# ScalarE order of the first layer: the exponents of the last four heads ahead of the third fill

**Profile.** One profiled execution on the slowest core, in us unless ns is written; L12 is line 12 of the kernel. 1 busy time (PEld: TensorE's weight loads), 2 busy tenths in 40 slices (PEclk: granted clock), 3 DMA queues, 4 the chain that ended last, 5 costly groups with the idle time before them and its releaser, 6 DMA issues. The chain is left out here.

```text
span 5075.7 us, 63190 instructions
## 1 busy us (share of the span) xinstructions
PE 4196.8 (83%) x19160; PEld 2929.9 (58%) x19160; DVE 2840.4 (56%) x5096; ACT 1699.1 (33%) x2714; POOL 927.1 (18%) x1049
## 2 busy tenths in 40 slices
PE   2799899889989989899767877778771399999998
PEld 1566666656666666666445554455541277777776
DVE  5566666666676666666344444444446455555553
ACT  1444444443444444444221111111110144444443
POOL 3122222222222222222100000000001122222221
PEclk8899999999999999999878887788875699999999
DMA  8222222222222222222110111110111155555553
GB/s 304 88 94 83 89 84 90 87 80 95 86 89 81 97 85 83 94 87 82 57 41 36 42 39 43 49 42 33 39 45 47 55 152 152 152 151 151 151 152 79
DMA packets 162308, 454.90 MB, mean 90 GB/s; under 512 B 21752, under 2 KB 24136, under 8 KB 161568
## 3 DMA queue, kind: packets, MB, share of 16 engines
q1 hardware_dynamic: 143536, 401.94, 23.4%
q0 software_dynamic: 18416, 48.55, 4.6%
HBM read 371.48 MB, written 79.44 MB: 89 GB/s over the span
## 5 line engine op out<-in xcount | busy, mean ns | idle before, releaser
L970 DVE TENSOR_TENSOR es<-es,gm 128x512 f32<-128x512 f32 x256 | 250.4, 983 | 475.6 <-ACT es L803 475.4
L596 PE MATMUL ring<-xnh,wt 128*128 128x512 f32 x1152 | 499.0, 433 | 17.8 <-ACT xnh L743 6.5
L597 PE MATMUL ring<-xnl,wt 128*128 128x512 f32 x1152 | 470.4, 408 | 0.0
L598 PE MATMUL ring<-xnh,wt 128*128 128x512 f32 x1152 | 469.4, 407 | 0.0
L706 PE MATMUL ring<-wcf,yb 128*128 128x512 f32 x1024 | 460.1, 602 | 0.0
L932 DVE SCALAR_TENSOR_TENSOR cv<-raw,cw,cv 128x512 f32<-128x512 f32 x432 | 352.2, 815 | 99.3 <-ACT cv L779 73.9
L1857 ACT CAST wdh<-wdr 128x1024 fp32r<-128x1024 f32 x176 | 184.2, 1048 | 471.2 <-PE psD L1842 289.1
L706 PEld LDWEIGHTS ring<-wcf,yb 128*128 128x128 f32 x1024 | 191.6, 192 | 217.3 <-issue 217.3
L1927 DVE TENSOR_TENSOR wdl<-wdr,wdh 128x1024 fp32r<-128x1024 f32 x176 | 215.3, 1225 | 177.8 <-ACT wdh L1857 177.8
L596 PEld LDWEIGHTS ring<-xnh,wt 128*128 128x128 f32 x1152 | 230.3, 200 | 136.8 <-issue 53.1
L1955 DVE TENSOR_TENSOR al<-av,ah 128x512 fp32r<-128x512 f32 (+1 forms) x176 | 121.8, 692 | 325.6 <-ACT ah L1874 325.6
(11 more groups left out here) (308 smaller groups left out, 8349.3 us busy)
## 6 DMA issues: line engine op xcount, KB each, us to landing
wt<-win_split SPq DMA_DIRECT2D x288, 512.0 KB, 3.3
wdr<-in_w_down SPq DMA_DIRECT2D x176, 512.0 KB, 3.6
wur<-in_w_up SPq DMA_DIRECT2D x32, 682.5 KB, 5.0
rows<-xrow SPq DMA_DIRECT2D x64, 272.0 KB, 2.1
gx<-in_x_ch SPq DMA_DIRECT2D x8, 2048.0 KB, 14.1
xc<-in_x_ch SPq DMA_DIRECT2D x16, 1024.0 KB, 5.3
xres<-in_x_tok SPq DMA_DIRECT2D x64, 256.0 KB, 3.5
tokens<-xres SPq DMA_DIRECT2D x64, 256.0 KB, 2.1
```

Of the source, the lines that this page charges most:

```text
L596: nc.tensor.matmul(out[:, :], wt[:, s, 0, q], xnh[:, i, :], start=(i == 0), stop=False)
L597: nc.tensor.matmul(out[:, :], wt[:, s, 0, q], xnl[:, i, :], start=False, stop=False)
L598: mm = nc.tensor.matmul(out[:, :], wt[:, s, 1, q], xnh[:, i, :], start=False, stop=(i == KC - 1))
```

**Old kernel.**

| | before |
|---|---|
| median of 3 runs | 5074.79 us (5074.06 to 5077.03) |
| profiled execution | 5077.55 us |
| its span | 5075.7 us |
| TensorE busy over the span | 4196.8 us (83%) |
| DVE | 2840.4 us (56%) |
| ACT | 1699.1 us (33%) |
| POOL | 927.1 us (18%) |
| mean granted TensorE clock | 0.902 |

**Computes.**

```python
xn = layernorm(groupnorm(x)) * ln_w + ln_b
zxbcdt = einsum('blc,dc->bld', xn, in_proj_w)      # z (1024), xBC (1152), dt (16)
xBC = silu(causal_conv4(xBC) + conv1d_b)           # xh (16 heads x 64), B (64), C (64)
dt = softplus(dt + dt_bias); A = -exp(A_log)
h = h * exp(dt * A) + dt * x_t B_t                 # per head, per token
y = h C_t + D * x_t
y = y * silu(z); y = y * rsqrt(mean(y*y) + EPS) * rms_w
c = relu(batchnorm(conv1x1(y @ out_proj_w.T)))
x = x + c
```

**Change tried.** Only ACT's list and its table of fills change. The entry a3 (Relu and Exp of the last four heads) moves ahead of F3. A new fill F6, used in chunk 0 alone, keeps n0 and n1 ahead of a3, where they stood in F3 before. z3 and z4 stay in F3 and so come after a3. In F4 of chunk 0, n2 and n3 go ahead of z5. In chunk 2, F3 (cs x4 h3) comes after a3; chunks 1 and 3 have nothing in ACT's F3.

ACT's order in chunk 0, from F2 on: before z2, a2, n0, n1, z3, z4, a3, z5, n2, n3, z6, z7; after z2, a2, n0, n1, a3, z3, z4, n2, n3, z5, z6, z7.

```diff
-        ACT_ORDER = "e0 e1 a0 F0 Osq bd F1 a1 F2 a2 F3 a3 F4 F5".split()
-        ACT_FILL = {(0, "F1"): "z0 z1", (0, "F2"): "z2", (0, "F3"): "n0 n1 z3 z4", (0, "F4"): "z5 n2 n3 z6", (0, "F5"): "z7",
+        ACT_ORDER = "e0 e1 a0 F0 Osq bd F1 a1 F2 a2 F6 a3 F3 F4 F5".split()
+        ACT_FILL = {(0, "F1"): "z0 z1", (0, "F2"): "z2", (0, "F6"): "n0 n1", (0, "F3"): "z3 z4", (0, "F4"): "n2 n3 z5 z6", (0, "F5"): "z7",
                     (1, "F2"): "b0 b1 b2 b3", (1, "F4"): "dt x0", (1, "F5"): "x1",
                     (2, "F0"): "h0", (2, "F1"): "x2 h1 p1", (2, "F2"): "x3 h2", (2, "F3"): "cs x4 h3", (2, "F4"): "x5 h4", (2, "F5"): "we x6",
                     (3, "F0"): "h5", (3, "F1"): "x7 h6", (3, "F2"): "x8 h7", (3, "F4"): "xe"}
```

**Predicted.** TensorE was taken to bound the kernel, by its waits, chiefly st's for o2, and the lower clock behind them. 54.0 + 26.6 + 14.9 = 95.5 us off 5074.8 gave 4979.3 us (72%), range 4965 to 5008.

**Effect.** New time over old: 0.982, so faster.

The changed kernel takes 4982.17 us (median of 4 runs, 4976.5 to 4988.08) against 5074.43 us for the kernel before in the runs beside it. The ratio is 0.982, with a 95% interval of 0.980 to 0.984: 92 us faster, where 95.5 were forecast. The profiled execution has a span of 4982.4 us.

What follows compares the result with a forecast made beforehand.

Steps and rivals of the forecast that it cites:

- (a): Chunk 0: with the exponents ahead of tanh of z3 and z4, st no longer waits for o2 in 15 places; 54.0 us.
- R3: Rival, chunk 0: another wait replaces that of st; if half stays and the lower clock with it, 5033 us; 6%.
- R4: Rival: nothing moves, because something other than their place held the exponents; 5075 us; 2%.
- (b): TensorE from st of chunk 0 to dx of the next chunk: the clock stays up, 13.09 us per slot; 26.6 us.
- (c): Chunk 2: exponents ahead of cs, x4 and h3 let m3 and o1 come sooner, shortening yo's wait in chunk 3; 14.9 us.
- The value of 18.8 us: Chunk 2's gain if POOL's power were 0.3 us shorter than in chunk 3, without the rule on shared SBUF interfaces.
- R2: Rival: only one of two places works; in chunk 2 the later cs, x4 and h3 eat the gain; 4994 us; 8%.
- the balance of the clock: Falls of TensorE's clock behind yo: 6 in 16 slots kept in the sum; nine more, 14.4 us, only in the range.
- R1: Rival: the low clock stays, coming behind yo's wait for ce; the 26.6 us are lost, 5006 us; 10%.
- R5: Rival: TensorE reaches z7 6.4 us earlier and waits for its weight tile; a 15 us landing gives 5090 us; 2%.

Runs made afterwards that it cites:

- e5: Changed kernel plus one unused copy on ACT (2.75 us) ahead of the Relu of chunk 0; 4981.98 us (one run).
- e7: Changed kernel plus one unused copy on ACT (7.02 us) ahead of the Relu of chunk 0; 5058.25 us (one run).
- e3: Changed kernel, but in chunk 0 tanh of z3 stands ahead of the exponents and only z4 behind; 4984.62 us (one run).
- e2: Changed kernel with ACT's old order in chunk 0, so only chunk 2 changed; 5059.13 us, ratio 0.9974 to the kernel before.
- e8: Changed kernel with DVE's product ce moved from behind xb and gb to right behind xa; 4947.45 us, ratio 0.975 to the kernel before.
- e6: Changed kernel plus one unused copy on ACT (5.53 us) ahead of the Relu of chunk 0; 5022.97 us (one run).
- e1: Changed kernel with ACT's old order in chunk 2, so only chunk 0 changed; 4992.8 us, ratio 0.984 to the kernel before.
- e4: Changed kernel, but F4 of chunk 0 on ACT in its old order, z5 n2 n3 z6; 4978.68 us (one run).

**Why the prediction was right, and where it missed.**

**(a), the wait of st, held.** 54.0 us forecast, 53.8 measured; m3, o1 and o2 came as worked out, with 3.5 us of room, which e5 to e7 measured and e3 used up. e7 shows the cause: the same delay put back by another instruction brings back the same wait. R3 (another wait ends last) falls, since nothing between d2 and dx waits; R4 as well.

**(b), the clock from st to dx, held.** 26.6 us forecast, 27.6 measured, 13.02 us in each slot where I took 13.09.

**(c), chunk 2, held.** 14.9 us forecast, 14.8 measured; e2 shows it alone. The rows of chunk 3 were the right model: the 1.18 us from rv to o1, with a power of 0.84 us, came out as 1.19. The value of 18.8 us, for a pair that doesn't disturb each other, would have been 4 us off (its own sum, 14.9 and 4, is 18.9); here the rule of the Trainium skill (GPSIMD Engine Reference, Key points) and the row pointed the same way. R2 falls: cs and x4, put behind the exponents, delayed nothing.

**The step that failed is the balance of the clock.** The sum had the clock behind yo as it was, 6 falls, and only the range allowed for more. There were 13 (12 of them in the first 15 slots, against 5), and yo1 to st1 gave back 8.7 us of the gain. R1 was right in this part, and wrong in that the clock between st and dx would fall all the same. Two gains were not in the sum either: 3.9 us at the starts of slots, with 102 us at the lower clock instead of 113, and 1.4 us in the last slot. The three parts alone came to 96.2 us; that the total lies within 3 to 4 us of the forecast is in part luck, since what was left out nearly cancelled. That the falls hang on yo's wait for ce is shown by e8: with 0.96 us of waiting instead of 2.37 they are gone, but for one in the last slot. Why there are more of them when st doesn't wait is open. What the runs show is a pattern, from one profiled execution of each: 6 falls behind yo before, 5 in e2, 4 in e7 and 3 in e6, all of which have the wait of st, against 13 after, 8 in e1 and 11 in each of e3, e4 and e5, where st doesn't wait (e3 but for the last slot). The wait of yo is the same in all of them, 2.37 us (2.26 in the first and last slot). The falls don't look random: but for the last slot, e1 has them in every second slot, and the changed kernel has none in every fourth.

**R5**, the weight tiles, didn't come up: z7 starts at 796.57, 7.7 us behind d2 and so behind the end of z4, with no wait for a transfer.

**What to carry to other kernels.**

An in-order engine that serves two chains should take the work whose input is ready before the work that waits for a producer: here the Relu and Exp were 7 us late behind two tanh, each of which waited for a projection. The price is best read where the wait ends, on the busy engine, and the room left (3.5 us here) tells how far the order may still be bent for nothing. A stall that is removed also gave back the time at the lower clock behind it here; but then the clock fell more often behind another, shorter stall, which hadn't changed.

**What was not expected of the hardware.**

- TensorE's clock fell to its 1.2 GHz level behind waits of 1.8 to 1.9 us (e6, 6 of 15 places) and behind yo's 2.4 us (6 of 16 slots before, 13 after), at 1.5 to 1.7 us each time but in the last slot, not only behind the waits of 3.4 us (14 of 15 before).
- A DVE product of 128x1024 f32 with two operands in SBUF took 1.22 us with POOL's product elsewhere and 2.90 us beside it, with hardly any spread (1211 to 1226 ns and 2865 to 2919 ns over 64 of each). Beside it, it ended 1.08 us after POOL's product each time. Moved away (e8), it gave 107 us over 64, but DVE's instructions as a whole only 10 us.
